# Cross-attention projections as two F32R passes over split weights, in an eight-core decoder layer

## The chip, the cores and the metric

The kernel runs on all 8 cores of one Trainium2 chip as one launch. Each core computes 2 of the 16 batch entries and takes no data from the others. The metric is the device time in microseconds (us) of the slowest core, as the median of repeated runs. A profile is one execution, taken on all cores; unless a core is named, times are of core 4, the slowest of that execution, counted from its first instruction.

The engines: PE (TensorE, matrix products), DVE (VectorE), ACT (ScalarE), POOL (GpSimd), and SP (SyncE), whose queue issues most DMAs. Each executes its own instructions in order and waits on semaphores that others raise. F32 is a full four-byte float. F32R is the reduced four-byte float format of TensorE; a value that is rounded to it (upper part) and the rest (lower part) together carry the full value.

## The reference

A decoder layer, on x (16 x 56 x 256) and a context ctx (16 x 1500 x 256), where every sublayer has a layer norm ahead of it and adds to x:

```python
x = x + attn(layernorm(x))            # 16 heads of 128, causal, rotary
x = x + xattn(layernorm(x), ctx)      # the part that is changed lies in here
x = x + ffn(layernorm(x))             # 16 experts, top 4

def _fp8_linear_pertensor(x, wq, w_scale, in_scale):
    xq = _div_clamp_fp8(x, in_scale)  # x / in_scale, clipped, rounded to fp8
    return jnp.einsum('bsi,oi->bso', xq * in_scale, wq) * w_scale

# in xattn: four projections of the same ln_out
q  = _ln(_fp8_linear_pertensor(ln_out, wq,  wq_scale,  q_in_scale ))  # 16 heads
k  = _ln(_fp8_linear_pertensor(ln_out, wk,  wk_scale,  k_in_scale ))  #  8 heads
v  =     _fp8_linear_pertensor(ln_out, wv,  wv_scale,  v_in_scale )   #  8 heads
qx = _ln(_fp8_linear_pertensor(ln_out, wqx, wqx_scale, qx_in_scale))  # 16 heads
core = gqa(q, k, v)                   # over the 56 tokens
xout = gqa(qx, kx, vx)                # over the 1500 rows of ctx
return einsum(fp8(concat(core, xout)), wproj) * scales
```

in_scale has one value for each of the 256 input features, w_scale is one number. Both can be multiplied into the source, as the kernel before does, or into the weights, feature by feature.

## The kernel before

All 112 tokens of a core lie in one tile. The work is written as four phases, attention (0 to about 97 us), cross (to 176), context (to 342) and experts. In the first three every engine walks one list of steps, and each executes the steps that concern it. The list is made by sorting: each step has a time in units of one projection, its chunk's number plus a constant lag of its kind (`X_SOURCE_LAGS`, `X_CHUNK_LAGS`, `X_HEAD_LAGS` and so on, written out by hand at the head of each phase). The lags set nothing but the order in which steps come on each engine; `cross_loads`, `attention_loads` and `context_loads` do the same for the DMAs on SP's queue.

**The cross phase.** `X_CHUNKS` names 12 projections ("k 0", "q 0", "q 1", "v 0" ...), each of 112 tokens by 512 columns (4 heads). For each of the four kinds ACT makes a source (step "source", L804, divides by in_scale into bf16), DVE rounds it to fp8 ("source_q", `quantise`, L104 to L108, a chain of five small instructions) into `xq`, and ACT multiplies it by in_scale times w_scale ("source_s", L811). PE then projects (L957): `xq` is stationary, the weights `w` (128 x 2 x 512, F32, four buffers, loaded at L246) move. A projection's two matrix products are F32 and appear as four MATMUL instructions. DVE takes statistics of the result ("stats", L901 to L907), POOL raises the variance to the power -1/2 ("power", L874, L876), ACT normalises ("apply", L825), PE turns the heads ("turn", L967), ACT reads them ("turn_read", L841); scores, softmax, mixture and quantisation of the head group follow (L919 to L934). A projection waits until the result two chunks back is read.

Between these steps PE works through the keys of the context: 24 of the 48 units of `KeyUnits` lie in this phase. A unit is six F32R products of 125 x 512 (L207), a square on ACT (L165), a sum on DVE (L191), and for every four units a power on POOL (L183). Their input is split into an upper part (`split_hi`, ACT, L158) and a lower part (`split_lo`, POOL, L172). At the end of the phase DVE and ACT split the query into `q_hi` and `q_lo` (L845, L910).

**The end of the context phase.** The output projection runs over 32 heads in 16 steps "project" (L1442, L1443), two heads each. Its weights come by DMA on SP's queue (L1201, 256 KB each), are split by ACT (`projection_hi`, "p_hi", L1277) and by POOL or DVE in turn (`projection_lo`, "p_lo", L1181). The first 512 KB loads of expert weights ("expert", L121) stand between them in the queue. The last head group needs "mix 5" on PE, then "mixture 5" on ACT (L1265), then "out 5" on PE (L1427), then "quantise 5" on DVE.

**Fillers.** `keep_busy` (L292) issues F32 products of 128 columns whose result nobody reads, `FILL[0]` of them at the start, `FILL[1]` behind the first turned x, `FILL[2]` ahead of the experts; behind these come `FILL[3]` small F32R products (L1629).

## Time and profile before

Three runs: 397.4 us median (397.01 to 397.92).

| | |
|---|---|
| profiled execution, device time | 396.29 us |
| its span, first to last instruction, slowest core (4) | 394.5 us |
| spans of the cores 0 to 7 | 393.2, 389.1, 387.3, 391.5, 394.5, 388.1, 390.2, 393.6 us |
| busy, core 4: PE / DVE / ACT / POOL | 371.8 / 232.3 / 204.6 / 119.8 us |
| data moved | 53.18 MB, 135 GB/s |

The profile's page gives for each engine the time in which at least one of its instructions ran, for each group of instructions its total and the mean duration of one, and the idle time ahead of the group with what ended it. Instructions of one engine overlap at their ends, so that a duration is more than the distance from one start to the next: 48 products of a stretch with a mean of 394 ns can start every 233 ns. For sums it is the distance that counts. "PEclk" is TensorE's granted clock: 1.00 is 2.4 GHz and 0.50 is 1.2 GHz.

### The profile page before, as it was taken

To read this page: it belongs to the slowest core of one execution; us is meant where nothing else is said; L and a number is where in the kernel's file an instruction comes from. 1 tells how busy PE (TensorE), PEld (TensorE's weight loads), DVE (VectorE), ACT (ScalarE), POOL (GpSimd) and SP (SyncE) were. 2 spreads that over 40 slices of the span, in tenths; PEclk is the share of its full clock that TensorE was granted. 3 is DMA by queue.
4 is the path that set the end of the run, shared out by engine and by line. 5 is a ranking of instruction groups with operands and counts; after the bars stand their busy time and mean duration, and the time that the engine had idled before them with its cause. 6 is when DMAs were issued, how large, how long until landed. Compare 5 with 4: busy or idle time off the path is not lost.

```text
span 394.5 us, 6043 instructions; the slowest of 8 cores (387.3 to 394.5 us)
## 1 busy us (share of the span) xinstructions
PE 371.8 (94%) x2110; PEld 306.9 (78%) x2110; DVE 232.3 (59%) x597; ACT 204.6 (52%) x417; POOL 119.8 (30%) x111
## 2 busy tenths in 40 slices
PE   5799999998999999979899999999999997999996
PEld 5366776886766766667789999998999886989994
DVE  1976646653584767852654555428236572578885
ACT  1345665643767675852877477257455763131110
POOL 2333637666436544751103021012110143200000
PEclk9599999999999999998999999999999997899999
DMA  7955071830844320018497505035452359998000
GB/s 184 314 129 196 12 229 27 250 122 0 190 127 137 108 106 0 28 56 176 100 235 185 158 19 169 10 78 118 119 142 95 112 151 332 339 338 281 4 2 12
DMA packets 21149, 53.18 MB, mean 135 GB/s; under 512 B 2800, under 2 KB 7936, under 8 KB 20992
## 3 DMA queue, kind: packets, MB, share of 16 engines
q1 hardware_dynamic: 20304, 51.50, 44.8%
q10 hardware_dynamic: 816, 1.30, 1.4%
q8 instruction: 17, 0.28, 0.3%
q14 instruction: 12, 0.10, 0.1%
HBM read 52.58 MB, written 0.21 MB: 134 GB/s over the span
## 4 chain that ended last, share of the span: by engine, by line
PE 78%; DVE 8%; ACT 6%; DMA 5%; issue 2%; POOL 1%; SPq 1%; DVEq 0%; ACTq 0%
PE banks L207 16%; PE banks L1416 13%; PE banks L1394 10%; PE banks L1640 7%; PE banks L619 5%; PE banks L1402 4%; PE banks L957 4%; PE banks L1649 4%; DMA a_b_raw<-attn_b_dram 2%; PE banks L654 2%; DMA c_stage<-proj_w_dram 2%; ACT c_P L1239 2%; PE banks L1427 2%; DMA inv_dev<-deviation_rows 1%; ACT PT_hi L1252 1%
## 5 line engine op out<-in xcount | busy, mean ns | idle before, releaser
L1348 DVE TENSOR_TENSOR PT_lo<-banks,PT_hi 125x512 fp32r<-125x512 f32 x42 | 27.7, 686 | 38.1 <-ACT PT_hi L1252 37.9
L1416 PE MATMUL banks<-PT_hi,c_c_hi 125*128 125x256 f32 (+1 forms) x144 | 44.3, 308 | 0.1
L1252 ACT ACTIVATE PT_hi<-banks 125x512 fp32r<-125x512 f32 x42 | 23.8, 597 | 38.0 <-PE banks L1402 38.0
L1416 PE MATMUL banks<-PT_lo,c_c_hi 125*128 125x256 f32 (+1 forms) x144 | 43.3, 301 | 0.0
L1416 PE MATMUL banks<-PT_hi,c_c_lo 125*128 125x256 f32 (+1 forms) x144 | 43.3, 301 | 0.0
L191 DVE TENSOR_REDUCE kss<-sq 125x4 f32<-125x512 f32 x48 | 32.4, 681 | 13.3 <-ACT sq L165 13.0
L1309 POOL TENSOR_TENSOR c_c_lo<-sq,c_c_hi 125x768 fp32r<-125x768 f32 x8 | 14.7, 1844 | 77.8 <-ACT c_c_hi L1285 77.8
L165 ACT ACTIVATE sq<-banks 125x512 f32<-125x512 f32 x48 | 28.7, 599 | 18.5 <-PE banks L207 18.5
L183 POOL TENSOR_TENSOR krs<-kss,mhalf 125x16 f32<-125x16 f32 x12 | 35.4, 2952 | 1.0
L1394 PE MATMUL banks<-cT_hi,q_hi 128*128 128x500 f32 x84 | 34.8, 414 | 0.6 <-ACT rows L222 0.6
L1394 PE MATMUL banks<-cT_hi,q_lo 128*128 128x500 f32 x84 | 33.6, 400 | 0.0
L1394 PE MATMUL banks<-cT_lo,q_hi 128*128 128x500 f32 x84 | 33.3, 397 | 0.0
L1246 ACT ACTIVATE c_P<-c_P,c_rsum 128x500 f32<-128x500 f32 x42 | 28.4, 705 | 2.5 <-DVE c_rsum L1343 2.5
L1333 DVE CUSTOM_DVE_ANT_0 c_P<-banks,inv_dev 128x1500 f32<-128x1500 f32 x12 | 20.7, 1721 | 13.2 <-PE banks L1394 13.1
L1239 ACT ACTIVATE c_P<-c_P,c_ebias 128x1500 f32<-128x1500 f32 x14 | 21.7, 1551 | 12.6 <-DVE c_ebias L1339 12.6
L1402 PE MATMUL banks<-ident,c_P 128*125 128x128 f32 x168 | 24.1, 278 | 4.1 <-ACT c_P L1246 3.1
L1402 PEld LDWEIGHTS banks<-ident,c_P 128*125 128x125 f32 x168 | 21.9, 187 | 7.6 <-ACT c_P L1246 6.5
L1416 PEld LDWEIGHTS banks<-PT_lo,c_c_hi 125*128 125x128 f32 x144 | 27.3, 190 | 0.5
L1416 PEld LDWEIGHTS banks<-PT_hi,c_c_hi 125*128 125x128 f32 x144 | 27.3, 189 | 0.6 <-issue 0.2
L1416 PEld LDWEIGHTS banks<-PT_hi,c_c_lo 125*128 125x128 f32 x144 | 27.3, 189 | 0.0
L619 PE MATMUL banks<-w,a_xT 128*112 128x512 f32 x48 | 24.8, 642 | 2.0 <-DMA w<-w_dram 2.0
L1554 ACT ACTIVATE d_sg<-d_a 128x224 f32<-128x224 f32 x16 | 6.3, 392 | 33.5 <-DVE d_a L1573 33.5
(273 smaller groups left out, 885.2 us busy)
## 6 DMA issues: line engine op xcount, KB each, us to landing
w<-w_dram SPq DMA_DIRECT2D x24, 512.0 KB, 6.2
w_in_q<-w_dram SPq DMA_DIRECT2D x7, 512.0 KB, 8.6
d_w<-w_dram SPq DMA_DIRECT2D x14, 256.0 KB, 11.3
stageT<-ctxT_dram SPq DMA_DIRECT2D x14, 250.0 KB, 5.2
d_w<-w_dram SPq DMA_DIRECT2D x6, 512.0 KB, 12.6
sq<-ctx_dram SPq DMA_DIRECT2D x8, 375.0 KB
stageT<-proj_w_dram SPq DMA_DIRECT2D x9, 256.0 KB, 6.8
spare<-attn_wo_dram SPq DMA_DIRECT2D x4, 512.0 KB, 7.1
```

Of the source, the lines that this page charges most:

```text
L165: act.activation(k.sq[u % 4], k.p_keys[u % 2][0:TT_C], ACT.Square, scale=float(D) ** -0.5).then_inc(k.k_squared, 1)
L183: pool.tensor_tensor(out, sums, half, ALU.pow).then_inc(k.k_powed, 1)
L191: dve.tensor_reduce(out, k.sq[u % 4], AX_X, ALU.add).then_inc(k.k_summed, 1)
L207: ins = pe.matmul(k.p_keys[u % 2][0:TT_C].rearrange("p g e -> p (g e)"), x[:, kc, t0:t0 + TT_C], w[:, kc, half * CH:(half + 1) * CH], star ...
L619: pe.matmul(k.pj[n % 2], xT[:, kc, :], k.w[n % NW][:, kc, :], start=kc == 0, stop=False)
L1239: act.activation(P[i % 2][:], P[i % 2][:], ACT.Exp, scale=SCALE, bias=ebias[:, i % 2:i % 2 + 1], accum_out=esum[:, i % 4:i % 4 + 1]).then_ ...
L1246: act.mul(at, at, rsum[:, i % 4:i % 4 + 1]).then_inc(scaled, 1)
L1252: act.activation(k.PT_hi[0:TT_C, SLOT_OF[i], 4 * r:4 * r + 4, :], turned_at(i, r), ACT.Copy).then_inc(PT_hi_done, 1)
L1348: dve.tensor_tensor(k.PT_lo[0:TT_C, at[0], at[1], :], turned_at(i, r), k.PT_hi[0:TT_C, at[0], at[1], :].bitcast(F32), ALU.subtract).then_i ...
L1394: ins = pe.matmul(scores(i)[:, t, :], x[:, kc, b, m * QR:(m + 1) * QR], c[:, kc, :], start=n == 0, stop=n == len(terms) - 1)
L1402: ins = pe.transpose(turned_at(i, r)[:, a, :], P[i % 2][:, j * TT_C:(j + 1) * TT_C], k.ident[:])
L1416: ins = pe.matmul(mixed_at(n, kc), c[:, j, kc * 128:(kc + 1) * 128], p[0:TT_C, slots(n), j, :], start=j == 0 and t == 0, stop=j == NT_C - ...
```

## The change

The four sources are no longer multiplied by in_scale: `xq` holds the bare fp8 values, in F32R ("source_s" is gone: eight instructions of ACT). For each chunk and each half kc of its weights, ACT multiplies w by the scale and rounds to F32R ("w_upper", 128 x 512), and DVE makes the rest, w times scale minus upper ("w_lower", one `scalar_tensor_tensor` of 128 x 512). In two halves it is otherwise: of chunk 6 the first half is scaled ahead by DVE and its lower part is made by POOL, and of chunk 9 the first upper half is made by DVE. So ACT has 23 uppers, DVE 23 lowers, one scale and one upper, POOL one lower. The parts lie in three buffers each, in memory that `q_hi` and `q_lo` take later; for it the first "query_hi" waits until all projections are done. A projection is four F32R products instead of two F32 ones. It waits for the rounded source and for both lower parts of its chunk, and the load of a weight buffer waits for the lower parts of the chunk that had it instead of its projection. `once_loaded` only reuses semaphores.

All lags were set anew. Evaluated, they give these orders: in the cross phase "w_upper c" stands some 1.6 chunks and "w_lower c" some 1.1 chunks ahead of "project c"; on DVE "w_lower 0" stands behind "source_q 1", and "k_sums 31" to "k_sums 46" stand one place or so later than before. At the end of the context phase ACT has "mixture 5" behind "p_hi 10" (before: behind "p_hi 12"), PE has "out 5" behind "project 2" (before: "project 4"), DVE has "quantise 5" ahead of "p_lo 13" (before: behind it), and SP's queue has "expert 2" behind "projection 14" and "expert 3" behind "projection 15" (before: behind "projection 9" and "projection 10"), while "expert 4" is behind 15 instead of 13. The other reorderings are of one or two places. `FILL` goes from (6, 5, 6, 20) to (6, 16, 8, 11).

```diff
-NW = 4
-FILL = (6, 5, 6, 20)
+NW, NWX = 4, 3
+FILL = (6, 16, 8, 11)
 def load_weights(sp, k, c):
-    wait(sp, k.projected, c - NW + 1)
+    old = c - NW
+    if old < NA:
+        wait(sp, k.projected, old + 1)
+    else:
+        for on, done in enumerate(k.wx_lo_done):
+            wait(sp, done, made_by(X_LOWER_ON, on, old - NA))
     sp.dma_start(k.w[c % NW][:], k.d_w[c]).then_inc(k.w_loaded[c % NW], 16)
...
-X_SOURCE_LAGS = {"source": -7.26, "source_q": -2.6, "source_s": -0.76}
-X_CHUNK_LAGS = {"stats": 0.19, "power": 0.6, "apply": 1.51, "turn": 1.93, "turn_read": 2.34}
+X_SOURCE_LAGS = {"source": -6.69, "source_q": -2.24}
+X_WEIGHT_LAGS = {"w_scale": -1.8900000000000001, "w_upper": -1.62, "w_lower": -1.07}
+X_UPPER_ON = ((0, 0), (0, 0), (0, 0), (0, 0), (0, 0), (0, 0), (0, 0), (0, 0), (0, 0), (1, 0), (0, 0), (0, 0))
+X_LOWER_ON = ((0, 0), (0, 0), (0, 0), (0, 0), (0, 0), (0, 0), (1, 0), (0, 0), (0, 0), (0, 0), (0, 0), (0, 0))
+X_CHUNK_LAGS = {"stats": 0.19, "power": 1.21, "apply": 1.51, "turn": 1.93, "turn_read": 2.12}
-X_UNIT_LAGS = {"k_project": -0.07, "k_square": 0.87, "k_sums": 1.76}
-X_UNIT_PARTS = ((8, -11.79, -2.21), (16, -1.66, 10.44))
+X_UNIT_LAGS = {"k_project": -0.07, "k_square": 0.87, "k_sums": 2.19}
+X_UNIT_PARTS = ((8, -10.49, -2.39), (16, -1.66, 10.53))
...
-        xq = sb("xq", [128, 4, KC, T2])
+        xq = sb("xq", [128, 4, KC, T2], F32R)
...
+        def w_scale(eng, c):
+            for kc in range(KC):
+                if X_LOWER_ON[c][kc] == 1:
+                    eng.wait_ge(k.w_loaded[(NA + c) % NW], 16 * ((NA + c) // NW + 1))
+                    hi, lo, w, s = w_parts(c, kc)
+                    eng.tensor_scalar(w, w, s, None, ALU.mult).then_inc(k.wx_scaled, 1)
+        def w_upper(eng, on, c):
+            for kc in range(KC):
...
+                eng.wait_ge(k.w_loaded[(NA + c) % NW], 16 * ((NA + c) // NW + 1))
+                wait(eng, projected, NA + c - NWX + 1 if c >= NWX else 0)
...
+                    ins = eng.mul(hi, w, s) if on == 0 else eng.tensor_scalar(hi, w, s, None, ALU.mult)
+                ins.then_inc(k.wx_hi_done[on], 1)
+        def w_lower(eng, on, c):
+            for kc in range(KC):
...
+                eng.wait_ge(k.wx_hi_done[maker], made_by(X_UPPER_ON, maker, c, kc))
+                hi, lo, w, s = w_parts(c, kc)
+                if on == 1:
+                    ins = eng.tensor_tensor(lo, w, hi.bitcast(F32), ALU.subtract)
+                else:
+                    ins = eng.scalar_tensor_tensor(lo, w, s, hi.bitcast(F32), ALU.mult, ALU.subtract)
+                ins.then_inc(k.wx_lo_done[on], 1)
...
-                if step == "source_s":
-                    i = X_SOURCE[sources[n]]
-                    act.wait_ge(xq_rounded, n + 1)
-                    for kc in range(KC):
-                        ins = act.mul(xq[:, i, kc, :], xq[:, i, kc, :], k.in_scale[:, i, kc:kc + 1])
-                    ins.then_inc(xq_done, 1)
+                if step == "w_upper":
+                    w_upper(act, 0, n)
...
                 if step == "project":
                     kind, j = X_CHUNKS[n]
-                    pe.wait_ge(xq_done, sources.index(kind) + 1)
-                    weights_there(pe, k, NA + n)
+                    pe.wait_ge(xq_rounded, sources.index(kind) + 1)
+                    for on, done in enumerate(k.wx_lo_done):
+                        wait(pe, done, made_by(X_LOWER_ON, on, n))
...
-                    for kc in range(KC):
-                        ins = pe.matmul(k.pj[n % 2], xq[:, X_SOURCE[kind], kc, :], k.w[(NA + n) % NW][:, kc, :],
-                                        start=kc == 0, stop=kc == KC - 1)
+                    terms = [(w, kc) for w in (k.wx_hi, k.wx_lo) for kc in range(KC)]
+                    for i, (w, kc) in enumerate(terms):
+                        ins = pe.matmul(k.pj[n % 2], xq[:, X_SOURCE[kind], kc, :], w[n % NWX][:, kc, :],
+                                        start=i == 0, stop=i == len(terms) - 1)
...
-C_MIX = (2.37, 2.31, 1.32, 1.41, 1.39, 2.09)
-C_GROUP_LAGS = {"mixture": 1.73, "out": 2.31, "quantise": 2.22}
+C_MIX = (2.37, 2.31, 1.33, 1.41, 1.39, 1.71)
+C_GROUP_LAGS = {"mixture": 1.65, "out": 2.31, "quantise": 2.22}
-C_PROJECT_LOADS = ((6, 11.64, 11.81), (10, 15.83, 21.11))
-C_EXPERT_LOADS = (15.8, 16.07, 17.5, 18.2, 19.55, 20.75, 21.2, 20.6, 20.8)
+C_PROJECT_LOADS = ((6, 11.64, 12.12), (10, 16.5, 19.21))
+C_EXPERT_LOADS = (15.8, 16.07, 18.73, 19.02, 19.55, 20.75, 21.35, 20.6, 20.8)
```

## Rows read from the trace of the kernel before

**Rows 1.** Core spans, the slowest core and one of the middle, with granted clock.
```profile
core 3: 391.5 us, clock 0.989
core 4: 394.5 us, clock 0.972
```
**Rows 2.** Stretches: us, busy of PE, PEld, DVE, ACT, POOL, PEclk, DMA share, GB/s.
```profile
97.40:110.92 13.52, 13.18 (x58) 10.23 (x57) 8.72 (x18) 10.12 (x25) 6.64 (x5) 1.00 0.69 156
110.92:162.93 52.01, 51.45 (x242) 34.25 (x240) 36.54 (x144) 35.67 (x102) 26.36 (x30) 1.00 0.26 86
```
**Rows 3.** Chain that ended last, cross phase: start us, us, engine, line, instructions.
```profile
118.05 1.72 PE banks L957 x4
125.66 1.41 PE banks L207 x6
```
**Rows 4.** Groups by shape, 88 to 176 us: busy us, mean ns, idle before.
```profile
L957 PE MATMUL banks<-w,b_xq 128*112 128x512 f32 x48 | 22.6, 592 | 0.0
L207 PE MATMUL banks<-wk_lo,PT_hi 128*125 128x512 f32 x48 | 18.9, 394 | 0.0
L811 ACT ACTIVATE b_xq<-b_xq,in_scale 128x112 f32<-128x112 f32 x8 | 2.7, 389 | 1.1 <-DVE b_xq L108 1.1
```
**Rows 5.** Instructions in order of time: splits on DVE, two squares on ACT.
```profile
323.00 0.69 DVE L1181 TENSOR_TENSOR wk_lo<-c_stage,wk_hi 128x512 fp32r<-128x512 f32 x1
323.61 0.68 DVE L1181 TENSOR_TENSOR wk_lo<-stageT,wk_hi 128x512 fp32r<-128x512 f32 x1
...
100.35 1.08 ACT L165 ACTIVATE sq<-banks 125x512 f32<-125x512 f32 x2
```
**Rows 6.** One line each: duration ns min/median/max, first and last start, form.
```profile
L547 DVE TENSOR_TENSOR wk_lo<-spare,wk_hi x4: 684/1280/1651, 14.1 to 23.4; 128x512 fp32r<-128x512 f32 x4
...
L451 ACT ACTIVATE wk_hi<-spare x4: 631/632/632, 12.7 to 20.0; 128x512 fp32r<-128x512 f32 x4
```
**Rows 7.** DVE and POOL in order of time, side by side, 106 to 111 us.
```profile
107.69 0.28 DVE L107 TENSOR_TENSOR b_xw<-b_xy,b_xm 128x224 bf16<-128x224 bf16 x1
109.77 1.24 DVE L107 TENSOR_TENSOR b_xw<-b_xy,b_xm 128x224 bf16<-128x224 bf16 x1
...
106.82 2.97 POOL L183 TENSOR_TENSOR krs<-kss,mhalf 125x16 f32<-125x16 f32 x1
109.72 1.17 POOL L172 TENSOR_TENSOR PT_lo<-stageT,PT_hi 128x500 fp32r<-128x500 f32 x1
```
**Rows 8.** PE in order of time at the start of the kernel.
```profile
5.47 2.05 PE L292 MATMUL banks<-ident 128*128 128x128 f32 x10
...
9.53 2.81 PE L619 MATMUL banks<-w,a_xT 128*112 128x512 f32 x4 [2.00 <-DMA w<-w_dram]
```
**Rows 9.** Table of stretches at the start, columns as in Rows 2.
```profile
10.00:12.00 2.00, 2.00 (x5) 0.77 (x3) 1.86 (x5) 0.00 (x0) 0.00 (x0) 0.62 1.06 348
16.00:18.00 2.00, 2.00 (x5) 1.55 (x6) 1.93 (x4) 0.00 (x0) 1.51 (x2) 0.50 0.98 256
```
**Rows 10.** ACT in order of time, end of the context phase.
```profile
330.96 0.63 ACT L1277 ACTIVATE PT_hi<-stageT 128x512 fp32r<-128x512 f32 x1
331.50 0.64 ACT L1265 ACTIVATE c_UT<-banks 128x256 f32<-128x256 f32 x2
```
**Rows 11.** PE in order of time, the same stretch.
```profile
329.01 0.28 PE L1443 MATMUL banks<-cT_lo,core 128*112 128x256 f32 x1
332.19 2.90 PE L1427 MATMUL banks<-c_UT,c_wv 128*128 128x112 f32 x12 [2.90 <-ACT c_UT L1265]
```
**Rows 12.** Table of stretches, end of the context phase, columns as in Rows 2.
```profile
326.00:328.00 2.00, 2.00 (x19) 2.00 (x18) 1.06 (x1) 0.00 (x0) 0.52 (x1) 1.00 1.02 394
334.00:336.00 2.00, 2.00 (x12) 2.00 (x11) 1.45 (x4) 0.84 (x2) 0.14 (x1) 0.50 1.04 376
```
**Rows 13.** Chain that ended last, ahead of the experts.
```profile
343.44 1.92 PE banks L1629 x20
345.36 0.24 PE banks L1632 x2
```

More of the change, by code:

```diff
@@ L240, in load_deviations, with made_by @@
             row += n
+def made_by(places, on, c, kc=KC - 1):
+    return sum(place == on for n in range(c + 1) for half, place in enumerate(places[n]) if n < c or half <= kc)
 def load_weights(sp, k, c):
-    wait(sp, k.projected, c - NW + 1)
+    old = c - NW
[4 more added lines that the diff above has]
+            wait(sp, done, made_by(X_LOWER_ON, on, old - NA))
     sp.dma_start(k.w[c % NW][:], k.d_w[c]).then_inc(k.w_loaded[c % NW], 16)
@@ L384, in attention_phase @@
         bo = sb("bo", [T2, C])
-        loaded, x_loaded, b_loaded = k.loaded, sig("x_loaded"), k.b_loaded
-        wk_loaded = [sig(f"wk_loaded{half}") for half in range(2)]
-        tables_loaded = sig("tables_loaded")
+        loaded, x_loaded, b_loaded = k.loaded, k.once_loaded[0], k.b_loaded
+        wk_loaded, tables_loaded = k.once_loaded[1:3], k.once_loaded[3]
         wo_loaded = k.wo_loaded
@@ L666, in attention_phase @@
         return Phase(sync, scalar, gpsimd, vector, tensor)
[L669 to L678 removed]
+X_VALUES = 1.53
+X_SOURCE_LAGS = {"source": -6.69, "source_q": -2.24}
[3 more added lines that the diff above has]
+X_CHUNK_LAGS = {"stats": 0.19, "power": 1.21, "apply": 1.51, "turn": 1.93, "turn_read": 2.12}
+X_HEAD_LAGS = {"score": 2.09, "greatest": 2.46, "exp": 2.92, "sum": 3.12, "weigh": 3.44, "turn_w": 3.65, "turn_w_read": 3.86, "mix": 4.61, "smooth": 4.99, "quantise": 6.95}
+X_QUERY_LAGS = {"stats": 0.55, "power": 0.81, "apply": 1.58, "turn": 2.68, "turn_read": 2.8}
+X_SPLIT_LAGS = {"query": 3.62, "query_hi": 3.63, "query_lo": 3.78}
+X_UNIT_LAGS = {"k_project": -0.07, "k_square": 0.87, "k_sums": 2.19}
+X_UNIT_PARTS = ((8, -10.49, -2.39), (16, -1.66, 10.53))
 X_POWER_LAG = 6.64
[L680 removed]
+X_PART_LAGS = {"ctx_hi": -3.08, "ctx_lo": -2.17}
 X_WEIGHT_LEAD = 8.7
[L682 removed]
+X_PART_LOADS = (-16.32, -8.73, -4.42)
 X_DEVIATION_LOADS = (-13.91, -9.85)
 X_STORES = (-17.49, 22.08)
[L685 to L687 removed]
+X_TURN = -7.58
+X_ROWS_AT = (-11.71, 59.76)
+X_ROWS = {"rows_turn": -2.09, "rows_read": 1.42}
 def cross_order():
@@ L697, in cross_order @@
             steps += [(c + lag, name, len(sources) - 1) for name, lag in X_SOURCE_LAGS.items()]
-        steps += [(c, "project", c)]
+        steps += [(c, "project", c)] + [(c + lag, name, c) for name, lag in X_WEIGHT_LAGS.items()]
         steps += [(c + X_VALUES, "values", c)] if kind == "v" else [(c + lag, name, c) for name, lag in (X_QUERY_LAGS if kind == "x" else X_CHUNK_LAGS).items()]
@@ L866, in gpsimd @@
             for step, n in order:
+                if step == "w_lower":
+                    w_lower(pool, 1, n)
                 if step == "norm_x":
@@ L890, in vector @@
                     layer_norm_twice(dve, link, k, 1, stats[:], mv[:], ve[:], shift[:], rstd, xn[:], k.x[:])
+                if step == "w_scale":
+                    w_scale(dve, n)
+                if step == "w_upper":
+                    w_upper(dve, 1, n)
+                if step == "w_lower":
+                    w_lower(dve, 0, n)
                 if step == "source_q":
@@ L1036 @@
 NPC = NT_C // PC
-C_SCORE = (-0.27, 0.0, 0.01)
-C_TURN = (0.92, 1.11, 1.16)
+C_SCORE = (-0.28, 0.0, 0.01)
+C_TURN = (0.92, 1.02, 1.16)
 C_HI = (0.88, 1.17, 1.22)
@@ L1747, in decoder_layer @@
         k.sq = [buffer[0:TT_C, j] for buffer in sq for j in range(2)]
+        k.wx_hi, k.wx_lo = ([nc.alloc_sbuf_tensor_at(f"wx{j}_in_{under}", [128, KC, CH], F32R, offset=start[under] + 4 * CH * (1 + j * KC)) for j in range(NWX)]
+                            for under in ("q_hi", "q_lo"))
+        k.wx_hi_done, k.wx_lo_done = ([sig(f"wx_{part}_done{kc}") for kc in range(KC)] for part in ("hi", "lo"))
+        k.wx_scaled = sig("wx_scaled")
         k.stageC = [buffer[0:TT_C].rearrange("p j g e -> p (j g e)")[:, 0:PC * C].rearrange("p (t c) -> p t c", t=PC) for buffer in sq]
```

66 lines of the change are left out of this document (37 added, 29 removed).

## The prediction

> **What bounds the kernel now.** I read the spans of the cores first [rows 1]: core 4 ends last, 394.5 of the 396.29 us of its execution, and its mean clock is 0.972 where others have more; some of what makes it last is clock. Then the page's chain of waits, to see which stages it walks through, and the table of stretches for those that the change touches. The cross phase from its first projection to the last one's statistics is 52.01 us long, and PE is busy in 51.45 of them; DVE is busy in 36.54, ACT in 35.67, POOL in 26.36 [rows 2]. So PE sets its length and the others wait for it. In the end of the context phase it is otherwise: there DMA is at 1.02 and 1.04 of its engines' share [rows 12], and PE stands idle for 2.90 us ahead of "out 5" [rows 11]. The start has the same mark, 2.00 us of idle PE until the first weights land [rows 8], and a clock of 0.62 and then 0.50 after it [rows 9].
>
> **Part 1, what PE gains in the cross phase.** A projection's four F32 instructions take 1.72 us of the chain, a unit's six F32R products 1.40 us, 0.233 each [rows 3]. Both move 512 columns and have nearly the same count in the stretch, 48 of 592 ns and 48 of 394 ns [rows 4]. The new projection is four products of the second kind: 4 x 0.233 = 0.93 us. Twelve of them save 12 x 0.79 = 9.5 us of PE work, all of it in the 52 us, and leave PE with 42.5. If nothing else came late, the span would lose 9.5 us.
>
> **Part 2, what DVE and ACT have to do for it.** The nearest row to a lower part is the split of the output weights on DVE, the same size and also two inputs from SBUF: 0.69 us, and the next starts 0.61 us behind it [rows 5]. Ahead of "project 0" DVE makes two lower parts. From there to the last statistics it makes the other 21, and one scale and one upper, which no row has at this size; I take them at 0.6 too (a single-input operation should cost no more, down to 0.3 would save 0.6 us in all). That is 23 x 0.61 = 14.0 us. By the new order one sum (0.6) moves behind the last statistics and 0.5 of a source's rounding lies ahead of the first projection. DVE has 36.5 + 14.0 - 1.1 = 49.4 us of work in this stretch, and PE 42.5. ACT gets 20 of its 23 uppers there: alone one takes 0.63 [rows 6], back to back 0.48 [rows 5], so 9.6 to 12.6 us, less three of the four multiplications of a source (2.7 us for all eight instructions [rows 4], 2.0 for six): 35.7 + 10 - 2 = about 44, up to 46. POOL gets one lower part, near the 1.17 us of its split [rows 7], in 25 us of idle.
>
> So the bound moves from PE to DVE. The stretch can't be shorter than 49.4 us; it is longer by the time that DVE still has to wait. Today it waits 15.5 of 52 us, while PE never does. After the change ACT is at nine tenths too, and a head's chain runs through all four engines. I put the waits at 0 to 6 us and take 2: from below because PE has 7 us in hand, from above because DVE's order is fixed and it waits where a result is late. To this comes the port. DVE's two-input operations run 684 ns alone, but up to 1651 ns where POOL's splits run [rows 6], and the bf16 addition at 109.77 took 1.24 instead of 0.28 us until POOL's split had ended [rows 7]. In the stretch POOL has two splits and four multiplications of 112 x 448; a quarter of DVE's time would be lower parts, so I expect two to four meetings of half a microsecond, 1 us (0 to 3). The start of the stretch moves too: "w_lower 0" stands behind "source_q 1" and "k_sums 31", which end about 109.7, so that "project 0" starts near 111.5 instead of 110.9, 0.6 us later (0 to 1.5; before it DVE is idle in 4.8 of 13.5 us [rows 2], so the chain, not the load, sets it). Sum: 49.4 + 2 + 1 + 0.6 = 53.0 against 52.0, **1.0 us longer**, from 2.6 shorter (no wait at all) to 8 longer (every upper end).
>
> **The port, by the page.** The row says that only POOL's wide operations stop DVE: the addition at 107.69 took 0.28 us while POOL was within the 2.97 us of its power [rows 7]. The Trainium skill, SBUF — State Buffer, section "SBUF: two separate sides", says that DVE and GpSimd take the shared pair of ports as an exclusive lock for the whole instruction, and the other is fully blocked. By that rule the powers would stop the lower parts as well, which is a rival below.
>
> **What the rest of the phase does.** The loads of weights now wait for a lower part, which is earlier than the projection was; what stands behind them on SP's queue (two context parts) goes no later. "query_hi 0" waits for all projections; it stood behind "apply 10" and behind them anyway, so nothing. The sum that moved and its power end before "rows_turn 1"; nothing, or 0.6 us if DVE is late there. After the last statistics the steps are as before.
>
> **Part 3, the end of the context phase.** "mixture 5" (0.64 us) stood behind "p_hi 12" at 330.96, which waited for a DMA [rows 10]; PE had finished "project 4" at 329.3 and idled to 332.19, ran "out 5" at half the clock (2.90 us for 12 products), and was still at 0.50 at 334 to 336 [rows 11, 12]. Now "mixture 5" stands behind "p_hi 10", and 1 MB of expert weights no longer stands ahead of the loads that "p_hi 11" to "p_hi 14" need, at 394 GB/s some 2.7 us [rows 12]. If it goes as written, core 4 saves the 2.9 us of idle, less 0.9 for the two projections (eight products of 0.105 to 0.12, by the 19 that started in 2.00 us [rows 12]) that filled the time before and now come after, and half of the 2.90 us of "out 5" and about 1.4 of the projections, since the clock has no idle time to fall in: 4.8 us. What is late next is the chain "out 5", "quantise 5" on DVE to the last projections, and ten projections of about 0.45 us on PE cover it; without that cover it costs what DVE takes beyond them, up to 1 us. But the slowest core counts. Core 3, at 391.5 us [rows 1], has less of this to gain; after the change the cores lie closer and the last is likely to gain **3.5 us** (0 to 4.8). It would be 0 if the DMA queue stays the bound, since the bytes are the same.
>
> **Part 4, fillers and the start.** The ten instructions of five fillers took 2.05 us, 0.41 a filler [rows 8]. Sixteen run from 5.47 to 12.0, past the 9.53 at which the first weights are there: 2.5 us of delay on PE for the first projection. In exchange there is no idle time ahead of it, and the work that followed at 0.62 and 0.50 [rows 9] could run at 1.00, which halves some 8 us of busy PE up to 21 us. But DVE is the one who is late there (busy 1.86 and 1.93 of 2 us [rows 9]), and it waits for DMAs. I take -0.5 us (-2.5 to +1.5, the last where the clock was high anyway). Ahead of the experts the fillers end at 345.36 and the turn follows at once [rows 13]; nine small ones of 1.92 / 20 = 0.096 go and two of 0.13 x 2 come: -0.4 us (at most 0.6, then the layer norm is late). The remaining reorderings stay at 0 (1 either way): their phases are bound by PE, whose work is the same.
>
> **The sum.** Against the profiled 396.29 us: +1.0 - 3.5 - 0.5 - 0.4 = -3.4, that is 392.9. The median of the runs shown is 1.1 above that execution; I take it along: 397.4 - 3.4 = **394.0 us**.
>
> **The rivals.**
> 1. *DVE keeps up.* Lower parts or waits are cheaper than the rows say, the stretch ends at DVE's floor (-2.6), the core that ends last has all of part 3 (-4.8), and the start gives 0.5 more (-1.0, with -0.4 of the fillers): 397.4 - 2.6 - 4.8 - 1.4 = 388.6, say 389. For it: 15 us of idle DVE today. Against: the floor itself, and two engines at nine tenths.
> 2. *DVE falls behind, slower.* Place: the pair "w_lower c" then "stats" on DVE between the projections. Each lower part that comes while POOL holds the port, and each that waits for a late "w_upper", holds up the statistics behind it, and these hold PE by the two result banks. The other parts save 4.4, so it decides from 52.0 + 4.4 = 56.4 us on, which is 6.4 us of waits and port in place of my 3. At 10 us of them the stretch is 60, 8 longer: 397.4 + 8 - 4.4 = 401. For it: 1651 against 684 ns [rows 6]. The rule of the page belongs here: POOL is busy 26.4 of 52 us [rows 2], so half of 21 lower parts would wait about 1 us each, 10 us. Against it: 0.28 us at 107.69 [rows 7].
> 3. *The end doesn't give.* DMA sets the last projections and PE only waits later: 397.4 + 1.0 - 0.9 = 397.5.
> 4. *The change doesn't do what it says*: with the new stationary tile F32R products still start 0.43 us apart. Then PE has 52 us and the parts come on top; 398 to 400. Against it: the unit's products have the same kinds of tiles [rows 4].
>
> **How the numbers follow.** Forecast 0.45, rival 1 0.20, rival 2 0.17, rival 3 0.15, rival 4 0.03. 389 to 400 leaves out some 0.1 on each side. What a measurement of this kernel can tell is 0.2%, 0.8 us: faster is below 396.6, slower above 398.2. Faster: 0.40 of the forecast, all of rival 1, 0.04 of rival 3: 0.64. Slower: 0.02 of the forecast, rivals 2 and 4, 0.03 of 3: 0.24. The same: 0.12.
>
> **What would show it.** In the profile of the changed kernel: L957's successor with about 0.233 us from start to start, a stretch of 50 to 56 us with DVE busy in over nine tenths and PE in about 42 us; lower parts of 0.69 us with a few over 1 us beside POOL's wide operations; "out 5" without the wait for c_UT and at full clock; the clock at the start 1.00 from 10 us on. The prediction is wrong if the stretch is under 49 us (DVE was cheaper), over 57, or if the idle time ahead of "out 5" stays.

## The result: 0.8% slower, and where it went

The changed kernel takes 400.31 us (median), the kernel before 397.48 us in the same comparison: a ratio of 1.0077, 95% interval [1.0051, 1.0103]. The forecast was 394.0 us, faster. It missed the sign, and the time lies just outside its range of 389 to 400. (In some executions the cores of one die or both run at a lower clock, which the ratios leave out; on the chips of the first eight experiments one die did so in nearly every execution, of the kernel before too, so there I compare the other die, without the one execution of the context orders and the one of the attention orders in which it was low as well: with them the means are 392.8 +- 1.9 and 398.6 +- 3.3.)

In the profiled execution of the changed kernel core 6 ends last; the other cores lie at 394.7 to 397.5 us, against 387.3 to 394.5 for all eight before. Core spans with the granted clock:

```profile
core 1: 395.7 us, clock 0.982
core 6: 401.5 us, clock 0.964
```

The table of stretches, columns as in [rows 2]: first the cross stretch from the first projection to the last statistics, then two rows of the start and three behind the cross stretch, all of core 6; the last row is core 4 of before.

```profile
113.60:165.92 52.32, 44.73 (x244) 34.27 (x245) 50.32 (x167) 44.10 (x114) 30.83 (x30) 1.00 0.27 86
...
12.00:14.00 2.00, 2.00 (x8) 0.92 (x6) 0.66 (x1) 0.93 (x2) 1.29 (x1) 1.00 1.00 274
16.00:18.00 2.00, 0.46 (x1) 0.44 (x2) 2.00 (x3) 0.00 (x0) 0.34 (x1) 0.91 1.02 329
...
176.00:178.00 2.00, 2.00 (x9) 1.75 (x8) 0.40 (x1) 0.77 (x2) 0.00 (x0) 0.50 0.32 129
180.00:182.00 2.00, 2.00 (x8) 1.89 (x9) 0.49 (x1) 0.00 (x0) 0.00 (x0) 0.50 0.00 0
188.00:190.00 2.00, 2.00 (x6) 1.61 (x5) 0.00 (x0) 0.00 (x0) 2.00 (x2) 0.50 0.73 123
...
178.00:180.00 2.00, 2.00 (x6) 1.58 (x6) 0.00 (x0) 0.00 (x0) 1.21 (x1) 0.50 0.47 43
```

Beside [rows 2] one sees that PE has lost its load (51.45 to 44.73 us) and DVE has taken it over (36.54 to 50.32 of 52.32), so the stretch is as long as it was. New is the idle PE at 16 to 18 us. PE at half its clock behind the cross stretch is not new, but it comes sooner and lasts longer: on core 4 of before the clock was 0.93 in the row from 176, 0.50 in the one from 178 and 0.72 in the one from 180, while on core 6 of the changed kernel every row from 172 to 190 has 0.50.

PE's waits, in us in total, times, longest: first of 154 to 192 us, then of 8 to 66, then of 330 to 350.

```profile
PE banks L1073 <- POOL sc L933: 2.5, 1, 2.5
PE banks L217 <- DVE q_lo L970: 1.3, 1, 1.3
PE banks L1046 <- DVE q_lo L970: 1.3, 1, 1.3
PE banks L1051 <- DVE q_lo L970: 0.7, 1, 0.7
...
PE banks L207 <- DVE wk_lo L556: 3.2, 1, 3.2
PE banks L638 <- DVE tok L580: 0.9, 1, 0.9
...
PE banks L1504 <- DVE PT_lo L1243: 0.7, 1, 0.7
```

The second to fourth lines are waits for lower parts of the query, 3.3 us in all. Before, core 4's waits from 154 to 177 us were 0.4 for the softmax weights from POOL (the first line's kind) and 0.2 for q_lo beside the 1.3 that stayed. The last line answers to [rows 11]: the idle 2.90 us ahead of "out 5" are gone, and what is left there is 0.7 for a split of the output weights.

Milestones by the starts of PE's products (L619 is L628 in the changed kernel, L957 L1019, L1394 L1456, L1416 L1478, L1443 L1505), core 4 before and core 6 after; the difference is the growth of each piece:

| piece | before | after | growth |
|---|---|---|---|
| first to last projection of attention | 9.5 to 65.4 | 12.0 to 67.6 | -0.3, and 2.5 later |
| last of these to first cross projection | to 110.9 | to 113.6 | +0.5 |
| to last cross projection | to 162.1 | to 164.4 | -0.4 |
| to first score product | to 176.7 | to 186.2 | **+7.2** |
| to last mix product | to 327.6 | to 337.2 | +0.1 |
| to last output projection | to 340.9 | to 346.2 | **-4.3** |

The remaining 1.7 of the 7.0 us between the two cores lie behind the last output projection. Below I call the piece from the last cross projection to the first score product the tail of the cross phase. On core 6 the loss sits in it; on core 4 of the changed kernel attention itself runs from 10.7 to 69.9, 3.3 us more than before.

Core 6 is an extreme. The tail is 14.6 or 14.7 us on all eight cores of before. In the changed kernel it is 15.3 to 15.6 on three, 19.1 to 19.3 on four and 21.8 on core 6. Attention takes 57.8 to 59.2 us on the seven other cores, against 54.9 to 57.1 on the eight of before.

### The profile page after: what moved, and what is told of

It reads as the page before. It is cut to its first block, busy times and chain, and to the rows that moved or that the text cites. A ratio compares the mean times of both kernels' runs of the same rounds, so it can differ in the third digit from the quotient of the medians.

```text
span 401.5 us, 6146 instructions; the slowest of 8 cores (394.7 to 401.5 us)
## 1 busy us (share of the span) xinstructions
PE 371.0 (92%) x2127; PEld 313.7 (78%) x2127; DVE 249.8 (62%) x622; ACT 215.7 (54%) x432; POOL 123.9 (31%) x112
## 3 DMA queue, kind: packets, MB, share of 16 engines
q1 hardware_dynamic: 20304, 51.50, 44.1%
## 4 chain that ended last, share of the span: by engine, by line
PE 63%; DVE 16%; DMA 7%; ACT 6%; issue 4%; POOL 3%; SPq 1%; ACTq 0%; POOLq 0%; DVEq 0%
PE banks L1478 13%; PE banks L1456 10%; PE banks L207 10%; PE banks L1702 8%; PE banks L1464 5%; PE banks L1711 4%; PE banks L628 4%; DMA spare<-ctx_wk_dram 3%; DVE wx_in_q_lo L825 3%; DMA stageT<-proj_w_dram 2%; PE banks L1051 2%; PE banks L663 2%; DVE kss L191 2%; ACT c_P L1301 2%; DMA inv_dev<-deviation_rows 2%
## 5 line engine op out<-in xcount | busy, mean ns | idle before, releaser
L1478 PE MATMUL banks<-PT_hi,c_c_hi 125*128 125x256 f32 (+1 forms) x144 | 44.3, 308 | 0.1
L1478 PE MATMUL banks<-PT_lo,c_c_hi 125*128 125x256 f32 (+1 forms) x144 | 43.3, 300 | 0.0
L1478 PE MATMUL banks<-PT_hi,c_c_lo 125*128 125x256 f32 (+1 forms) x144 | 43.3, 300 | 0.0
L1371 POOL TENSOR_TENSOR c_c_lo<-sq,c_c_hi 125x768 fp32r<-125x768 f32 x8 | 14.6, 1840 | 86.7 <-ACT c_c_hi L1347 86.7
L1456 PE MATMUL banks<-cT_hi,q_hi 128*128 128x500 f32 x84 | 35.3, 420 | 0.6 <-ACT rows L222 0.6
L1456 PE MATMUL banks<-cT_hi,q_lo 128*128 128x500 f32 x84 | 33.8, 402 | 0.0
L1456 PE MATMUL banks<-cT_lo,q_hi 128*128 128x500 f32 x84 | 33.6, 400 | 0.0
L1301 ACT ACTIVATE c_P<-c_P,c_ebias 128x1500 f32<-128x1500 f32 x14 | 21.7, 1548 | 12.9 <-DVE c_ebias L1401 12.9
L1478 PEld LDWEIGHTS banks<-PT_hi,c_c_hi 125*128 125x128 f32 x144 | 27.2, 189 | 0.6 <-issue 0.3
L1478 PEld LDWEIGHTS banks<-PT_lo,c_c_hi 125*128 125x128 f32 x144 | 27.3, 190 | 0.5
L1478 PEld LDWEIGHTS banks<-PT_hi,c_c_lo 125*128 125x128 f32 x144 | 27.3, 189 | 0.0
L628 PE MATMUL banks<-w,a_xT 128*112 128x512 f32 x48 | 23.2, 606 | 0.0
```

Source lines behind the costliest of these rows:

```text
L628: pe.matmul(k.pj[n % 2], xT[:, kc, :], k.w[n % NW][:, kc, :], start=kc == 0, stop=False)
L1301: act.activation(P[i % 2][:], P[i % 2][:], ACT.Exp, scale=SCALE, bias=ebias[:, i % 2:i % 2 + 1], accum_out=esum[:, i % 4:i % 4 + 1]).then_ ...
L1456: ins = pe.matmul(scores(i)[:, t, :], x[:, kc, b, m * QR:(m + 1) * QR], c[:, kc, :], start=n == 0, stop=n == len(terms) - 1)
L1478: ins = pe.matmul(mixed_at(n, kc), c[:, j, kc * 128:(kc + 1) * 128], p[0:TT_C, slots(n), j, :], start=j == 0 and t == 0, stop=j == NT_C - ...
```

## The experiments

For the first eight I give the slowest of the other die's four cores, as a mean over 6 to 11 executions with twice its standard error. Before is 394.9 +- 0.6 us there on the first chip and 394.8 +- 0.9 on the second. The last eight have a ratio to before with its 95% interval, of the slowest of all eight cores, so that their microseconds and those of the first eight are not quite the same measure.

**One part at a time on the kernel before.** The fillers:

```diff
-FILL = (6, 5, 6, 20)
+FILL = (6, 16, 8, 11)
```

> The kernel before with the new filler counts alone: sixteen instead of five at the start, eight instead of six, and eleven instead of twenty ahead of the experts. In the profile of the changed kernel a filler costs 0.26 us and the sixteen end at 9.74, beside the landing of the first weights, so they delay nothing. Theory 1 (the fillers are not what makes the changed kernel slow): ratio to before 0.997 to 1.001. Rival (they are past the weights, or the clock that they hold is spent elsewhere): 1.002 to 1.006.

397.7 +- 0.5: 2.8 us slower, the rival's side and beyond it. PE's waits at 324 to 346 us on core 6 show a part of it:

```profile
PE banks L1427 <- ACT c_UT L1265: 4.0, 1, 4.0
```

The old wait ahead of "out 5" [rows 11] is 3.2 to 4.2 on the four cores here, against 1.7 to 3.2 on the eight of before. The context orders alone (all lines C_... of the diff, nothing else):

> The kernel before with the new orders and loads of the context phase alone. Theory 1 (my step on the end of the context phase was right): the stretch from the last mix product to the last output projection gets 3 to 4 us shorter, ratio 0.990 to 0.993, and this kernel is faster than both. Rival (the gain in the changed kernel exists only because the cross phase shifted what runs beside it): ratio 0.997 to 1.001.

391.9 +- 0.7: 3.0 us faster, theory 1. From the last mix product to the last output projection the four cores take 8.0 to 8.9 us, against 9.6 to 13.3 before. The attention orders alone (all lines A_... of the diff):

> The kernel before with the new orders and loads of the attention phase alone. In the changed kernel the last projection of attention comes about 4 us later than before. Theory 1 (the attention orders cost as much as the cross phase): ratio 1.005 to 1.012. Rival (the orders only fit the new cross phase's loads, and the 4 us come from the DMAs that landed later in that one execution): 0.999 to 1.002.

396.9 +- 0.4: 2.0 us slower, the lower edge of theory 1; from first to last projection 57.7 to 60.3 us, against 55.1 to 57.1 before. The cross phase alone, with A_, C_ and FILL of before:

> The kernel with the two-pass cross projections and their orders, and the fillers, attention and context orders of before. Theory 1 (the loss sits in the cross phase: its 52 us stay as they are and its tail from the last projection to the first score grows by 3 to 6 us at half the clock): ratio 1.008 to 1.016. Rival (the cross phase is even, the loss comes from the attention orders): 0.998 to 1.003. My blind forecast for this part alone was +1.0 us, 1.0025.

396.1 +- 0.9: 1.2 us slower, less than theory 1, at the rival's edge and near the +1.0 of the forecast. But the four cores differ in the tail: 15.7 or 15.8 us on two and 18.6 on two, where it was 14.6 or 14.7 on each core before.

**What the parts are made of.** One line of the attention orders on the kernel before:

```diff
-A_CONTEXT = {"key_centre": (-5.8, -5.78, -0.97, 0.37), "key_hi": (-1.67, -0.16, 1.05, 1.59), "key_lo": (-1.81, -1.71, 1.27, 2.86)}
+A_CONTEXT = {"key_centre": (-5.8, -5.74, -2.26, 0.37), "key_hi": (-2.18, -0.17, 1.56, 1.59), "key_lo": (-1.81, -1.71, 1.27, 2.86)}
```

> The kernel before with one line of the attention orders changed: when the key tables' centre, upper and lower parts are made ("key_centre 2" then stands ahead of "key_lo 1" on VectorE). With all attention orders PE was busy 1.95 to 2.26 of 5 us at 15 to 20, where before it was 3.6 to 3.9, and the attention phase took 58 to 60 us instead of 55 to 57. Theory 1 (this swap makes most of it): PE idle again at 15 to 20, last attention projection 1.5 to 2.5 us later, ratio 1.004 to 1.007. Rival (it is the later load of the second weights, or the idle 0.92 us at 50 to 55): 0.999 to 1.002.

397.0 +- 0.8: 2.2 us, theory 1. The changed kernel with attention orders and fillers of before:

> The changed kernel with the attention orders and the filler counts of before: the two-pass cross phase and the new context orders together. On the cores at the higher clock, the cross phase alone cost 1.2 us and the context orders alone gave 1.7. Theory 1 (the parts add up; what made the changed kernel slower are the attention orders and fillers): ratio to before 0.997 to 1.001. Rival (the context orders give nothing once the cross phase has changed what comes beside them): 1.003 to 1.006.

394.8 +- 0.8: even with before, theory 1. This kernel then lost most of its lower parts, so that its result leaves out the lower half of the weights:

```diff
-ins = eng.scalar_tensor_tensor(lo, w, s, hi.bitcast(F32), ALU.mult, ALU.subtract)
+ins = eng.scalar_tensor_tensor(lo[:, 0:64], w[:, 0:64], s, hi[:, 0:64].bitcast(F32), ALU.mult, ALU.subtract)
...
-terms = [(w, kc) for w in (k.wx_hi, k.wx_lo) for kc in range(KC)]
+terms = [(w, kc) for w in (k.wx_hi, k.wx_hi) for kc in range(KC)]
```

> As the kernel with old attention orders, but each lower part on VectorE is made for 64 of 512 columns only and the second pass multiplies by the upper part again, so the lower half of the weights is left out of the result; PE's products are as many and as wide. VectorE loses some 21 x 0.65 = 13 us in the stretch from the first cross projection to the last statistics. Theory 1 (VectorE's work sets this stretch): 52 us become 43 to 46, ratio 0.975 to 0.985. Rival (the chains through four engines set it, and the busy VectorE only goes along): over 49 us, ratio above 0.99.

391.8 +- 1.8, 3.0 us less than with them. The table of stretches from the first to the end of the last projection, core 0 of the kernel with all lower parts:

```profile
111.80:164.70 52.90, 45.43 (x242) 35.06 (x242) 49.99 (x165) 44.11 (x114) 30.92 (x31) 0.97 0.26 86
```

and of the one with 64 columns:

```profile
109.90:158.80 48.90, 43.95 (x243) 33.91 (x242) 40.16 (x163) 44.50 (x115) 27.45 (x30) 1.00 0.29 93
```

Theory 1 is wrong: the ratio of 0.992 is the rival's, and the stretch of 48.9 us is just under the 49 that the rival named. DVE's work sets the length of the stretch, but as a shallow bound: 9.8 us less work on it shorten it by 4.0 us, on all four cores (47.9 from first to last projection, for 51.9 to 52.1). That the chain through all engines holds at 49 us, with ACT at 44.5 and PE at 44.0, is argued and was not tried by itself. The tail eats a part of the gain: it is 16.1 to 17.0 us on three of the four cores, and 21.4 on core 0.

Next, products that nobody reads, to keep PE busy, the first kind in the step "project", the second in the step "query":

```diff
+HOLD = 2
...
+if n >= 3:
+    for _ in range(HOLD):
+        pe.matmul(k.pj[n % 2][:, 0:128], k.ident[:, 0:T2], k.ident[:], start=True, stop=True)
 for on, done in enumerate(k.wx_lo_done):
...
+if n >= 3:
+    pe.matmul(k.pj[0][:, 0:128], k.ident[:, 0:T2], k.ident[:], start=True, stop=True)
```

> As the kernel with old attention orders, plus products of 128 columns on PE that nobody reads: two ahead of each cross projection from the fourth on, in the time in which it waits for VectorE, and one ahead of each of the last five query steps. Theory 1 (PE's idle time in the cross phase lowers the granted clock, and the tail from the last projection to the first score, 15 to 19 us instead of 14.6, runs at half of it): granted clock 1.00 from 150 to 185 on the undisturbed cores, tail 14.5 to 15.7 us, ratio 0.990 to 0.996 to before, 2 us under the kernel without them. Rival (the tail is long since VectorE's query parts come late, or the fillers only delay): the same time as without them or longer, 0 to +2 us.

396.5 +- 0.9, 1.7 us more than without them, the rival: theory 1's price is wrong. Its picture is half right. Core 0 without them:

```profile
164.00:172.00 8.00, 6.39 (x38) 5.58 (x38) 6.93 (x25) 5.54 (x13) 6.36 (x8) 0.93 0.05 8
172.00:180.00 8.00, 8.00 (x37) 7.39 (x35) 2.69 (x6) 2.90 (x5) 2.07 (x1) 0.64 0.22 88
180.00:188.00 8.00, 6.15 (x27) 4.94 (x27) 2.68 (x5) 2.28 (x4) 3.66 (x2) 1.00 0.47 100
```

and with them:

```profile
164.00:172.00 8.00, 6.31 (x45) 5.68 (x44) 6.42 (x23) 6.08 (x14) 6.83 (x8) 1.00 0.06 13
172.00:180.00 8.00, 6.14 (x39) 5.49 (x40) 3.67 (x8) 3.97 (x8) 1.00 (x2) 1.00 0.23 86
180.00:188.00 8.00, 8.00 (x30) 6.52 (x29) 2.16 (x4) 0.94 (x2) 3.60 (x2) 0.79 0.96 200
```

The tail shrinks (15.7 to 16.2 us on all four cores; on two the stretch ahead of it grew to 53.5), but on three of the four cores a fall of the clock now lies behind 180 us, in the scores, which are bound by PE: there scores and mixes take 150.1 us instead of 148.5. On core 1 it is gone, with no two microseconds under 1.00 from 130 to 216, and scores and mixes take 148.6. That core still needs 216.7 us from the first cross projection to the last mix product, while the same core without these products, where the clock falls at 158 to 164, needs 216.1: so there the clock gave back no more than the added products took.

**Do the parts add up?** The fillers again, first the sixteen of the start alone and then the two counts ahead of the experts alone, each on the kernel before; then all of them taken out of the changed kernel, then added to the context orders:

> The kernel before with sixteen fillers instead of five ahead of the first projection, and nothing else. All three new filler counts together cost the cores at the higher clock 2.9 us, while the attention phase ended no later (last projection at 63.6 to 66.7, 63.6 to 66.4 without them). Theory 1 (the start is neutral, as that trace shows): within 0.7 us of before on those cores, ratio 0.998 to 1.002. Rival (the fillers hold back the first projections, the old forecast's 2.5 us): 1.004 to 1.008.

1.0017 [0.9996, 1.0037], at theory 1's edge.

> The kernel before with the new filler counts ahead of the experts alone: eight and eleven instead of six and twenty. Theory 1 (the loss of 2.9 us comes from here: fewer fillers, an earlier idle stretch, and three of four cores started the experts at half the clock, 48 instead of 46.3 us from the turn to the last product): ratio 1.004 to 1.008. Rival (the loss lies ahead of them, in the wait of 4 us for a DMA before "out 5"): 0.999 to 1.002.

1.0023 [1.0006, 1.0041], 0.9 us: under theory 1, a little over the rival. The two come to 1.6 us, not the 2.8 of all three counts together, which were measured on other cores of another chip.

> The changed kernel with the filler counts of before. On the cores at the higher clock it took 396.0 us on average, 3.5 more than before; without its attention orders and its fillers 392.8. Theory 1 (the parts add up, the fillers cost 2.9): 393.1, ratio 1.001 to 1.004. Rival (the fillers' cost comes from the old wait for a DMA at the end of the context phase, which the new orders take away, so that they cost 0.8 or less here): 395.2 or more, ratio 1.006 to 1.009.

1.0097 [1.0062, 1.0131]: the rival and a little beyond. Without the new fillers the changed kernel isn't faster.

> The kernel before with the new context orders and the new filler counts, and neither the cross phase nor the attention orders. The context orders alone took the cores at the higher clock from 392.5 to 390.0 us. Theory 1 (the fillers cost 2.9 wherever they stand): 392.9, ratio 1.000 to 1.003. Rival (they cost only through the wait for a DMA that the new context orders take away): 390.0 to 390.8, ratio 0.993 to 0.996.

0.9907 [0.9884, 0.993]: the rival, and beyond it. **This is the fastest version found**, 393.24 against 397.40 us, and it beats both kernels. So the fillers cost something over the old context orders and nothing over the new, which remove the wait for c_UT. That they cost through this wait fits the sixteen of the start (2.2 to 4.5 us on the eight cores, against 1.7 to 3.2 before), but not clearly the counts ahead of the experts (1.5 to 3.4), and isn't shown.

So from here on the parts are put on top of this kernel. Attention orders added:

> The kernel before with all new orders, attention and context, and the new fillers: everything of the change but the cross phase. Context orders and fillers alone measured 0.9907. Theory 1 (the attention orders cost 2.4 us here too): 0.9965 to 0.9985. Rival (their cost, too, came from the wait for a DMA at the end of the context phase): 0.990 to 0.993.

0.9993 [0.997, 1.0017]: 3.4 us (0.0086 of 397.4; with both intervals +- 1.3), more than either theory. PE's waits at 8 to 66 us, core 4, first without the attention orders:

```profile
PE banks L207 <- ACT cT_hi L158: 2.1, 1, 2.1
PE banks L207 <- DVE wk_lo L547: 1.4, 1, 1.4
PE banks L619 <- DMA w<-w_dram: 0.5, 1, 0.5
```

then with them:

```profile
PE banks L207 <- DVE wk_lo L547: 3.5, 1, 3.5
PE banks L207 <- ACT cT_hi L158: 2.4, 1, 2.4
PE banks L629 <- DVE tok L571: 0.9, 1, 0.9
```

The wait for wk_lo is 2.1 us longer, and one for tok is new. The cross phase added instead:

> The changed kernel with the attention orders of before alone: cross phase, context orders and fillers. Theory 1 (the cross phase costs 2.8 us where the context orders are there): 0.9965 to 0.999. Rival (it costs the 1.0 us of the forecast): 0.992 to 0.9945.

0.9983 [0.9951, 1.0014]: 3.0 us (+- 1.6), theory 1. Two of its cores, 0 and then 4, eight microseconds at a time:

```profile
156.00:164.00 8.00, 7.79 (x40) 6.32 (x38) 6.80 (x26) 4.53 (x11) 6.17 (x6) 0.79 0.01 2
...
172.00:180.00 8.00, 6.11 (x31) 4.93 (x32) 2.69 (x6) 4.12 (x8) 2.02 (x2) 1.00 0.34 84
...
156.00:164.00 8.00, 5.49 (x37) 4.42 (x35) 7.76 (x30) 5.84 (x15) 5.49 (x6) 1.00 0.01 3
...
172.00:180.00 8.00, 8.00 (x33) 7.46 (x34) 3.64 (x9) 2.46 (x5) 2.82 (x1) 0.57 0.25 89
```

Same instructions, but on core 0 the clock falls while DVE is the bound, and its tail is 15.7 us (162.0 to 177.7); on core 4 it falls in the tail, and the tail is 19.2 (164.5 to 183.7). Of the eight cores three are of the first kind (0, 1, 6) and three of the second (4, 5, 7); on cores 2 and 3 the clock falls in both, and the tail is 18.6. The slowest is of the second kind. The fall under DVE's bound has a price too: from first to last projection the cores with it take 51.8 to 52.1 us, those without it 50.8 to 51.0.

Then the wait of 2.45 us for the last softmax weights (first line of PE's waits above) was to be taken away: the reciprocal "sum 3" stands behind the five operations of "quantise 1" on VectorE.

```diff
+    steps = in_order(steps)
+    steps.remove(("quantise", 1))
+    steps.insert(steps.index(("sum", 3)) + 1, ("quantise", 1))
+    return steps
```

> The kernel just named, with "sum 3" (a reciprocal, 0.17 us) ahead of "quantise 1" (five operations, 1.9 us) on VectorE; the same work. PE's wait of 2.45 us for the scaled weights of the last cross head gets 1.5 to 1.9 us shorter. Theory 1 (that idle time is what lets the clock fall at the end of the phase): no granted clock under 0.9 from 158 to 182 on most cores, the tail from the last cross projection to the first score 14.5 to 15.7 us on all cores instead of 15.7 or 18.6, and 1 to 3 us less than the kernel just named: ratio 0.991 to 0.996. Rival (VectorE is the bound, and the clock falls somewhere else): within 0.5 us of it.

1.0077 [1.0038, 1.0115]: 3.7 us (+- 2.0) slower than the kernel just named, neither theory. PE's waits at 154 to 184 us, core 0:

```profile
PE banks L1083 <- DVE b_y L991: 2.6, 1, 2.6
PE banks L217 <- DVE q_lo L973: 1.3, 1, 1.3
PE banks L1049 <- DVE q_lo L973: 1.3, 1, 1.3
PE banks L1054 <- DVE q_lo L973: 0.7, 1, 0.7
PE banks L1076 <- POOL sc L936: 0.6, 1, 0.6
```

The wait shrank to 0.6 and came back as 2.6 us for the next result of the same engine, "smooth 3". From first to last projection the eight cores take 51.5 to 53.3 us, against 50.8 to 52.1 in the kernel just named. On five of eight cores the clock falls in the tail, as there; but core 7's tail is 21.7 us, as core 6's in the changed kernel (21.8), which no core of the kernel just named has in its profile. In four of the ten executions that the ratio uses one or two cores end at 401 to 402 us; of the kernel just named none ended later than 397.4. The two facts are not shown to be one: in the profile of this kernel the core with the tail of 21.7 us ends at 397.9. And the other six executions still average 399.5 us against 397.3, so late single cores are a part of the loss and not all of it. At last the swap of key tables undone, on top of all other new orders but the cross phase:

> The kernel before with the new attention and context orders and fillers, but with the key tables made in the old order on VectorE ("key_lo 1" ahead of "key_centre 2"). On the old kernel that swap alone cost 1.9 of the 2.4 us of all attention orders. Theory 1 (it is most of it here too): within 0.6 us of the context orders and fillers alone, 0.991 to 0.9935. Rival (the rest of the attention orders, among them the later scales and the 0.92 us of idle PE at 50 to 55, costs as much): 0.995 to 0.998.

0.9936 [0.9909, 0.9963], on theory 1's side: the swap is 0.0057, 2.3 us (+- 1.4) of the 3.4, and on cores 2 and 6 the wait for wk_lo is back at 1.4 us. The remaining attention orders are 0.0029, 1.2 us, less than the 1.4 that the two intervals leave open, with the wait for tok still there (0.9 us on core 4).

## Why the prediction was wrong, step by step

The chain by the ratios of the last eight and of the changed kernel, in us of 397.4: context orders and fillers -3.7; attention orders +3.4; cross phase +3.0; sum +2.7, measured with all of them +3.1. The attention and the cross term are each known to about 1.5 us, the measured 3.1 to 1.0. The forecast had -4.4, 0 and +1.0, which is -3.4.

- **Part 1 held in its price.** A second pair of products of L1019 starts 0.46 us behind the first (115.97 and 116.43 below), 0.23 each. PE's busy time in the stretch fell to 44.7 us and not to 42.5. The rows of PE, DVE and POOL in order of time, and a last one of POOL from before:

```profile
115.97 0.62 PE L1019 MATMUL banks<-wx_in_q_hi,b_xq 128*112 128x512 f32 x2
116.43 0.63 PE L1019 MATMUL banks<-wx_in_q_lo,b_xq 128*112 128x512 f32 x2
...
128.83 1.41 DVE L825 SCALAR_TENSOR_TENSOR wx_in_q_lo<-w,in_scale,wx_in_q_hi 128x512 fp32r<-128x512 f32 x2
132.05 1.08 DVE L966 TENSOR_SCALAR b_hnm<-b_hmv 112x4 f32<-112x4 f32 x1
134.44 1.81 DVE L825 SCALAR_TENSOR_TENSOR wx_in_q_lo<-w,in_scale,wx_in_q_hi 128x512 fp32r<-128x512 f32 x1
...
126.39 0.80 POOL L930 TENSOR_TENSOR b_hsh<-b_hnm,b_hrs 112x4 f32<-112x4 f32 x1
127.50 3.18 POOL L183 TENSOR_TENSOR krs<-kss,mhalf 125x16 f32<-125x16 f32 x1
131.81 1.29 POOL L823 TENSOR_TENSOR wx_in_q_lo<-w,wx_in_q_hi 128x512 fp32r<-128x512 f32 x1
134.54 1.16 POOL L172 TENSOR_TENSOR PT_lo<-stageT,PT_hi 128x500 fp32r<-128x500 f32 x1
...
122.55 0.20 POOL L876 TENSOR_TENSOR b_hsh<-b_hnm,b_hrs 112x4 f32<-112x4 f32 x1
```

- **Part 2's stretch held**: DVE 50.3 us for 49.4, ACT 44.1 for 44, the stretch 52.3 for 52.4, its start 0.5 us later for 0.6. Two operations of DVE were held beside wide ones of POOL: one lower part of 21 beside a split (1.81 us instead of 0.74), and a scaling of 112 x 4 at 132.05 beside POOL's own lower part (1.08 instead of 0.17), 2.0 us in all. Before, one was held in the stretch, at 136.55 (1.36 us instead of 0.28), so the change added 0.9 for 1. The powers did not stop DVE: two lower parts at 128.83 took 1.41 us inside a power of 3.18, as long as any pair, and so rival 2's long form stayed away. By the Trainium skill, SBUF — State Buffer, section "SBUF: two separate sides", the whole instruction locks the other engine out. The trace disagrees for the power. For the split it agrees in that one of the two waited: the lower part, though it starts 0.10 us sooner, ends 0.55 us behind the split. It agrees the other way round as well, which I had not priced: POOL's product of 112 x 4 takes 0.20 to 0.26 us alone and 0.80 to 0.98 in the five places where it starts inside a pair of lower parts, and ends about with the pair (125.73 to 127.13 for the one at 126.39). That product stands in the chain from the statistics to the normalisation; what it cost wasn't measured.
- **The failed step of part 2** is "After the last statistics the steps are as before", priced at 0. The tail went from 14.6 to between 15.3 and 15.8 us on the better cores. A sum of keys (0.68 us at 173.25 on core 1) now stands between DVE's query parts, where before the last one stood ahead of the last statistics (162.34), and PE's waits for q_lo in the tail are 2.7 us instead of 1.5. I had seen the sum move and put it at nothing, or 0.6 if DVE is late. This loss comes from an order and not from the two passes; no run put the sum back. The tail went to 18.6 or 19.2 where the clock is at 0.50 in it. Before, the fall came later, at 174 to 182 in the scores, on six of the eight cores, which took 1.5 us more for scores and mixes than the two without it. I had taken the 7 us that PE gains as a reserve. They are idle time, and if the clock reacts to idle time they can be paid for in the next piece that PE bounds. That PE's idle time causes the fall isn't shown by itself: with some of it filled, a fall lay behind the tail on three of four cores and nowhere on the fourth, and with a wait moved it lay in the tail on as many cores as before.
- **The failed step of part 4** is "The remaining reorderings stay at 0 (1 either way): their phases are bound by PE". They cost 3.4 us, the largest single miss. Some two thirds are one swap on DVE at a place where my own [rows 6] showed lower parts of the key tables up to 1651 ns and [rows 9] a DVE busy 1.93 of 2 us. PE bounds the phase on average and not in its start, where PE's waits for wk_lo went from 1.4 to 3.5 us. I listed which steps moved on which engine and then didn't cost the ones that stood in front of a late consumer.
- **Fillers**: -0.9 forecast; alone +0.7 and +0.9 or, in the first measurement of all of them, +2.8; on the context orders nothing that the runs can tell. 0.41 us a filler was mis-sized from a start at half clock: the 32 instructions of sixteen took 4.21 us on core 4 (0.26 each), 5.91 on core 6. Their aim isn't met either: PE then waits 3.2 us for wk_lo on core 6, and the clock at 16 to 20 is 0.70 there and 0.50 to 0.59 on the seven others.
- **Part 3 held**: -3.7 with fillers for -3.5 and -0.9, the idle time ahead of "out 5" at most 0.4 us on any core, the piece up to the last output projection shorter by 4.3 us from the slowest core to the slowest. Rival 3 fell.
- **Rivals.** The side came out as rival 2 said, by other means: it put the loss between the projections, where nothing was lost, and none of my rivals had a place for it in the attention orders or the tail. The chance of 0.24 for slower (its terms add to 0.25) counted almost only cases of the cross stretch, which is the deeper error: a diff that redraws the orders of three phases had three places to lose in.

What stays open: whether the other attention orders cost anything (1.2 us, within the intervals; the wait for tok was not tried by itself); why on some cores the clock falls 10 us sooner than on others with the same instructions; and what gives a single core the tail of 21 us. On core 6 of the changed kernel the clock is at 0.50 from 172 to 190 us, where the other cores with the fall in the tail have it back by 182. A core ended later than 400 us in four of the 17 executions that the ratio uses. The other 13 average 399.5 us, still 2.0 over the median of before, so the loss is there without such a core.

## What to carry to other kernels

Take a load from the bounding engine and the gain ends where the next engine's load lies; here DVE took over at the same 52 us, so the fall of PE's load from 51.5 to 44.7 us was worth nothing. Cost each reordering of a busy second engine at the stretches where it is the late one, not by the phase's average. And measure parts against the kernel with the other parts in: a wait that one part removes hides or inflates the others (the fillers cost 2.8 us over the old context orders and nothing over the new; the cross phase 1.2 and 3.0, though these two differ by little more than their intervals allow).

## What the runs showed that I had not expected

The fall of the granted clock to 0.50 moves. It lies at 156 to 164 us, at 168 to 180, or in both places on cores of one execution, and behind 180 when the tail is filled. It costs about 1.1 us under DVE's bound, about 3 in the tail and 1.5 in the scores. DVE's lower parts hold POOL too: 0.20 us of POOL became 0.80 where they met. And the slowest of eight cores is what counts: taking 2 us off one wait ("sum 3" first) made the median 3.7 us slower, more than any wait that moved, and for a part of it single cores that ended at 401 to 402 us; why they do is open.
